# Recommender tower: tables split through PSUM, pack loads by half batch, second layer in fp32r

### What is the reference?

```python
e = jnp.stack([tbl_0[ids[:, 0]], ..., tbl_26[ids[:, 26]]], axis=1)      # (2048, 27, 128)
interactions = jnp.einsum('bfd,bgd->bfg', e, e).reshape(B, F * F)
z = jnp.concatenate([r_bottom_mlp_out, interactions[:, TRIL_IDX]], axis=1)  # 128 + 351
h = jnp.concatenate([z, r_bottom_mlp_out], axis=1)                      # 607
h = jnp.maximum(h @ W_top1 + b_top1, 0.0)                               # 512
h = jnp.maximum(h @ W_top2 + b_top2, 0.0)                               # 256
y = h @ W_top3                                                          # 1
```

### What does the change do?

The even tile's packs are no longer loaded ahead of the odd tile's store, except in the last half; both tiles' packs come in one set of transfers, each over both tiles, behind the odd tile's store. The second layer uses three fp32r matmuls for each fp32 one, on a high and a low part of its weights and of the first layer's output; the first layer's bias is now one more row of its weights, and its output shares the buffers of the first layer's input. The third layer takes the samples as weights and gives a column of results for each tile; all results are transposed and stored at the end, not half by half. In the first half TensorE copies the high part of each table into the gram banks by an identity matrix, in pieces of up to 512 columns, and VectorE subtracts that copy from the staged table. The staging buffers are others: one is the second slot of the gathered rows, so the gathers of tile 1 wait for the tables that use it. The row ids of the gathers lie in ten slots, not sixteen.

```diff
+        def load_packs_of_half(eng, h):
+            both = grams[2 * h:2 * h + 2].rearrange("t s f g n -> (t s) f g n")
+            for f, g, n, c, k in PACKS:
+                eng.dma_start(packed[k:k + n, c, :].rearrange("k (s n) -> k s n", s=2 * QUADS),
+                              both[:, f, g:g + n, :].rearrange("s k n -> k s n")).then_inc(packs_loaded[c], 16)
...
                 store(2 * h)
-                if h:
+                if h == 0:
+                    load_w2(0)
+                if h + 1 == HALVES:
                     sp.wait_ge(packed_split, CH * h)
-                load_packs(sp, 2 * h, PACKS, packs_loaded)
+                    load_packs(sp, 2 * h, PACKS, packs_loaded)
...
                 store(2 * h + 1)
-                load_packs(sp, 2 * h + 1, PACKS if h + 1 < HALVES else SP_PACKS, packs_loaded)
-            sp.wait_ge(y_stored, 16 * HALVES)
+                if h + 1 == HALVES:
+                    load_packs(sp, 2 * h + 1, SP_PACKS, packs_loaded)
+                else:
+                    if h:
+                        sp.wait_ge(packed_split, CH * h)
+                    else:
+                        sp.wait_ge(w2_split, 1)
+                    load_packs_of_half(sp, h)
+            is_freed(sp, "y", 0)
+            sp.dma_start(out_v[0], y_rows[0:HALVES, :].rearrange("m (s b) -> m s b", s=QUADS)).then_inc(y_stored, 16)
+            sp.wait_ge(y_stored, 32)
...
             for t in range(TILES):
+                if t == 1:
+                    pool.wait_ge(table_lo, SPLIT_BY[max(n for n, to in enumerate(STAGE_OF) if to == 2)])
...
+            def copy_hi(pieces):
+                for p in pieces:
+                    n, a, count = PIECES[p]
+                    at = CHUNK_AT[TABLE_ORDER[n]] + a
+                    pe.wait_ge(table_hi, n + 1)
+                    if p >= 2:
+                        pe.wait_ge(table_lo, p - 1)
+                    nc.tensor.matmul(hi_banks[0:K, p % 2, 0:count * D], ident_hi, tab_hi[0:K, at:at + count, :].rearrange("p c d -> p (c d)"),
+                                     start=True, stop=True).then_inc(hi_copied, 1)
...
                 for c in range(chunks):
+                    if h == 0 and c == chunks - 2 and j + 1 < len(TWOS):
+                        copy_hi(PIECES_OF[j + 1][:2])
...
-                        last = nc.tensor.matmul(out, w2[:, c, m * P:(m + 1) * P], h1[:, c, :], start=(c == 0), stop=(c == M1 - 1))
+                        cols, at = slice(m * P, (m + 1) * P), H1_AT[c]
+                        nc.tensor.matmul(out, w2_hi[:, c, cols], x_hi[:, at, :], start=(c == 0), stop=False)
+                        nc.tensor.matmul(out, w2_hi[:, c, cols], x_lo[:, at, :], start=False, stop=False)
+                        last = nc.tensor.matmul(out, w2_lo[:, c, cols], x_hi[:, at, :], start=False, stop=(c == M1 - 1))
...
-                    last = nc.tensor.matmul(out, w3[:, c:c + 1], h2[:, c, :], start=(c == 0), stop=(c == M2 - 1))
+                    for t in range(HALF // P):
+                        last = nc.tensor.matmul(out[:, t:t + 1], h2[:, c, t * P:(t + 1) * P], w3[:, c:c + 1],
+                                                start=(c == 0 and t == 0), stop=(c == M2 - 1), skip_group_check=True)
...
-            def split_table(n):
+            def split_piece(p):
+                n, a, count = PIECES[p]
                 i = TABLE_ORDER[n]
-                rows = slice(CHUNK_AT[i], CHUNK_AT[i] + CHUNKS[i])
-                dve.wait_ge(table_hi, n + 1)
-                nc.vector.tensor_tensor(tab_lo[0:K, rows, :].rearrange("p c d -> p (c d)"), stage[n % STAGE][0:K, 0:CHUNKS[i] * D],
-                                        tab_hi[0:K, rows, :].rearrange("p c d -> p (c d)").bitcast(F32), ALU.subtract).then_inc(table_lo, 1)
+                rows = slice(CHUNK_AT[i] + a, CHUNK_AT[i] + a + count)
+                dve.wait_ge(hi_copied, p + 1)
+                nc.vector.tensor_tensor(tab_lo[0:K, rows, :].rearrange("p c d -> p (c d)"), stage[STAGE_OF[n]][0:K, a * D:(a + count) * D],
+                                        hi_banks[0:K, p % 2, 0:count * D], ALU.subtract).then_inc(table_lo, 1)
...
+            def split_h1(h):
+                for b in range(M1 // 2):
+                    at = H1_AT[2 * b]
+                    dve.wait_ge(h1_hi_ready, h * (M1 // 2) + b + 1)
+                    nc.vector.scalar_tensor_tensor(out=x_lo[:, at:at + 2, :].rearrange("p m n -> p (m n)"), in0=bank("mlp1", h, b), scalar=0.0,
+                                                   in1=x_hi[:, at:at + 2, :].bitcast(F32).rearrange("p m n -> p (m n)"),
+                                                   op0=ALU.max, op1=ALU.subtract).then_inc(freeing("mlp1", h, b), 1)
```

More of the change, by code:

```diff
@@ L22 @@
 TILE_SLOTS = 2
-STAGE = 3
+ID_SLOTS = 10
+STAGE_OF = [0, 1, 2, 1, 2, 0, 1, 0, 1, 0]
 def table_chunks(rows):
@@ L50, in dlrm_tower @@
     X_ORDER = [CH] + list(reversed(range(CH)))
-    X_ROWS = PAIR_ROWS + [D]
+    ONES = -(-PAIR_ROWS[-1] // QS) * QS
+    X_ROWS = PAIR_ROWS[:-1] + [ONES + 1, D]
     PACKS = []
@@ L83, in dlrm_tower @@
     TABLE_ORDER = [i for two, _, _ in TWOS for i in two]
+    PIECES = [(n, a, min(BANK // D, CHUNKS[i] - a)) for n, i in enumerate(TABLE_ORDER) for a in range(0, CHUNKS[i], BANK // D)]
+    SPLIT_BY = [len([1 for x, _, _ in PIECES if x <= n]) for n in range(NSEL)]
+    PIECES_OF = [[p for p, (n, _, _) in enumerate(PIECES) if TABLE_ORDER[n] in two] for two, _, _ in TWOS]
     SETS = [TWOS] + [FOURS] * (HALVES - 1)
@@ L145, in dlrm_tower @@
     take_mlp(HALVES - 1, "mlp1", "mlp2", "mlp3")
+    take("y", 0)
     ids_v = ids.rearrange("(n p) f -> p n f", p=P)
     bottom_v = bottom.rearrange("(m b p) d -> m p b d", b=HALF // P, p=P)
-    out_v = out.rearrange("(m s t b) one -> m t s (b one)", s=QUADS, t=2, b=QS)
+    out_v = out.rearrange("(m s t b) one -> t m s (b one)", s=QUADS, t=2, b=QS)
     grams = nc.dram_tensor("grams", [TILES, QUADS, NF, NG, QS], F32, kind="Internal").ap()
@@ L176, in dlrm_tower @@
-        b1 = sb("b1", [P, M1])
-        b2 = sb("b2", [P, M2])
-        h1 = sb("h1", [P, M1, HALF])
+        w2_hi = sb("w2_hi", [P, M1, H2], F32R)
+        w2_lo = sb("w2_lo", [P, M1, H2], F32R)
+        small = sb("small", [P, 2 * M2])
+        w3, b2 = small[:, 0:M2], small[:, M2:2 * M2]
         h2 = sb("h2", [P, M2, HALF])
+        y = row_id[:, 0:TILES].bitcast(F32)
+        y_rows = misc[0:TILES, CH * HALF:CH * HALF + P]
         packed = misc[:, 0:CH * HALF].rearrange("p (c n) -> p c n", c=CH)
@@ L181, in dlrm_tower @@
         bot = misc[:, CH * HALF:(CH + 1) * HALF].rearrange("p (b d) -> p b d", d=D)
[L182 to L188, removed]
@@ L189, in dlrm_tower @@
-        w1_raw = [h1[:, :, :].rearrange("p m n -> p (m n)").rearrange("p (c n) -> p c n", n=H1),
-                  h2[:, :, :].rearrange("p (o m) n -> p o (m n)", o=1)]
-        w1_bot = [packed[:, 0:2, :].rearrange("p c n -> p (c n)"), h2[:, :, :].rearrange("p m n -> p (m n)")]
+        PAIRS_AT, ODD_AT, H1_AT = 2, M1 + 1, [3, 4, 1, 2]
+        stage = [misc, inter[:, :, :].rearrange("p c n -> p (c n)"), emb[:, 1, :, :].rearrange("p f d -> p (f d)")]
+        assert max(CHUNKS) * D <= min(COLS * QS, NGA * D) and D * (HALF // P) == HALF and CH == 3 and len(TABLE_ORDER) == len(STAGE_OF)
@@ L193, in dlrm_tower @@
+        assert all(CHUNKS[i] * D <= (CH + 1) * HALF for n, i in enumerate(TABLE_ORDER) if STAGE_OF[n] == 0)
+        wide = [packed[:, 0:2, :].rearrange("p c n -> p (c n)"), h2[:, :, :].rearrange("p m n -> p (m n)")]
+        W1_ORDER = [2, 0, 1]
+        W1_WIDE = [0, 1, 1]
+        w2_raw = [wide[1 - half].rearrange("p (c n) -> p c n", n=H2) for half in range(2)]
+        ident_hi = tab_lo[0:K, CHUNK_AT[TABLE_ORDER[-1]] + CHUNKS[TABLE_ORDER[-1]] - 1, 0:K]
+        assert K <= D
         work = ctx.enter_context(nc.psum_tensor("work", [P, BANKS, BANK], F32))
@@ L195, in dlrm_tower @@
         gram = ctx.enter_context(nc.psum_tensor("gram", [P, 2, SPAN, SIDE], F32))
-        ids_loaded = [sem("ids_loaded_first"), sem("ids_loaded_rest")]
+        hi_banks = gram[:, :, :, :].rearrange("p n q c -> p n (q c)")
+        ids_loaded = [sem("ids_loaded_first"), sem("ids_loaded_second"), sem("ids_loaded_rest")]
         ids_bc_first = [sem(f"ids_bc_first_{j}") for j in range(len(TWOS))]
@@ L204, in dlrm_tower @@
         gram_zeroed = sem("gram_zeroed")
-        table_staged = [sem(f"table_staged_{i}") for i in range(STAGE)]
+        table_staged = [sem(f"table_staged_{i}") for i in range(1 + max(STAGE_OF))]
         table_hi = sem("table_hi")
         table_lo = sem("table_lo")
+        ident_hi_ready = sem("ident_hi_ready")
+        hi_copied = sem("hi_copied")
         w1_bot_loaded = sem("w1_bot_loaded")
-        w1_loaded = sem("w1_loaded")
+        w1_loaded = [sem(f"w1_loaded_{c}") for c in range(CH)]
+        w2_loaded = [sem(f"w2_loaded_{half}") for half in range(2)]
         w1_bot_summed = sem("w1_bot_summed")
@@ L212, in dlrm_tower @@
         w1_split = sem("w1_split")
```

(119 more changed lines are left out.)

64 lines of the change are left out of this document (28 added, 36 removed).

### What did one profiled run look like?

The page is one execution under the profiler, slowest core; times in us unless marked ns, Lnnn a source line. Parts: engine busy times, 40 slices in busy tenths (PEclk is TensorE's granted clock), DMA queues, the critical chain, the costliest instruction groups (busy, mean ns, idle before and its releaser), DMA issues.

```text
span 633.5 us, 10201 instructions
## 1 busy us (share of the span) xinstructions
PE 402.7 (64%) x4224; PEld 367.7 (58%) x4224; DVE 235.6 (37%) x300; ACT 137.7 (22%) x268; POOL 267.0 (42%) x283
## 2 busy tenths in 40 slices
PE   1754654946379381992729835495646948379956
PEld 1643643936279281992729735495536937279845
DVE  4963360922238040560407404092131813138100
ACT  2321220113023030321211221221302303023422
POOL 6876564074702736045540637207271173700010
PEclk9885675976779786896959968699686987779998
DMA  8941722131211422113211413114131141210120
GB/s 205 230 126 42 244 71 56 22 133 52 66 42 27 133 55 63 31 54 105 65 49 34 124 34 78 40 30 138 40 69 45 20 133 51 68 35 9 28 40 3
DMA packets 47255, 45.76 MB, mean 72 GB/s; under 512 B 35089, under 2 KB 37927, under 8 KB 46314
## 3 DMA queue, kind: packets, MB, share of 16 engines
q1 hardware_dynamic: 35608, 26.10, 16.0%
q0 software_dynamic: 8864, 17.87, 10.5%
q10 hardware_dynamic: 2738, 1.15, 0.7%
HBM read 39.52 MB, written 5.55 MB: 71 GB/s over the span
## 4 chain that ended last, share of the span: by engine, by line
PE 51%; issue 23%; another core or an unknown queue 12%; ACT 4%; DVE 4%; DMA 3%; SPq 2%; ACTq 1%; DVEq 0%
PE work L342 23%; PE gram L371 14%; PE work L354 4%; DVE onehot L482 3%; PE work L396 2%; PE work L398 2%; PE work L411 2%; PE work L397 2%; DMA inter<-in_tbl 2%; SPq L251 2%; ACT embT L451 1%; ACT embT L558 1%; PE work L419 1%; DVE tab_lo L467 1%
## 5 line engine op out<-in xcount | busy, mean ns | idle before, releaser
L314 POOL DMA_INDIRECT emb<-in_tbl,ids_all x272 | 263.5, 969 | 290.1 <-PE work L354 205.9
L482 DVE TENSOR_TENSOR onehot<-ids_bc,row_idf 125x1024 fp32r<-125x1024 int32 (+2 forms) x232 | 198.0, 921 | 196.9 <-PE work L342 177.3
L371 PE MATMUL gram<-embT 128*54 128x52 f32 x2048 | 102.9, 262 | 175.6 <-issue 143.0
L371 PEld LDWEIGHTS gram<-embT 128*54 128x54 f32 x2048 | 90.8, 178 | 191.9 <-issue 174.2
L342 PE MATMUL work<-onehot,tab_hi 125*128 125x256 f32 x672 | 175.1, 299 | 36.0 <-DVE onehot L482 28.6
L342 PE MATMUL work<-onehot,tab_lo 125*128 125x256 f32 x672 | 169.7, 291 | 0.0
L342 PEld LDWEIGHTS work<-onehot,tab_hi 125*128 125x128 f32 x672 | 134.1, 200 | 42.5 <-issue 23.3
L342 PEld LDWEIGHTS work<-onehot,tab_lo 125*128 125x128 f32 x672 | 134.5, 200 | 0.0
L558 ACT COPY embT<-work 128x512 f32<-128x512 f32 (+1 forms) x41 | 30.3, 794 | 227.8 <-remote 120.9
L507 DVE TENSOR_TENSOR x_lo<-misc,x_hi 128x256 fp32r<-128x256 f32 (+1 forms) x24 | 8.8, 417 | 129.5 <-ACT x_hi L578 113.9
L396 PE MATMUL work<-x_hi,w_hi 128*128 128x256 f32 (+1 forms) x128 | 37.9, 296 | 10.5 <-DVE x_lo L507 8.4
(11 more groups left out here) (33 smaller groups left out, 130.5 us busy)
## 6 DMA issues: line engine op xcount, KB each, us to landing
ids_bc<-in_sel_ids SPq DMA_DIRECT2D x7, 1280.0 KB
grams<-inter SPq DMA_DIRECT2D x64, 84.5 KB
emb<-in_tbl,ids_all POOLq DMA_INDIRECT x272
inter<-in_tbl SPq DMA_DIRECT2D x3, 448.0 KB
h<-in_tbl SPq DMA_DIRECT2D x3, 448.0 KB
ids_bc<-in_sel_ids SPq DMA_DIRECT2D x4, 256.0 KB, 5.6
misc<-in_bottom SPq DMA_DIRECT2D x8, 128.0 KB
misc<-in_tbl SPq DMA_DIRECT2D x2, 448.0 KB
```

Source lines behind the costliest of these rows:

```text
L314: pool.indirect_dma_start(out=emb[:, t % TILE_SLOTS, f, :], out_offset=None, in_=gather_tables[f], in_offset=bass.IndirectOffsetOnAxis(ap= ...
L371: last = nc.tensor.matmul(gram[side * SIDE:side * SIDE + TWO * NF, n % 2, q, 0:COLS], two.rearrange("d s f -> d (s f)"), two[:, :, 0:NG], ...
L482: nc.vector.tensor_tensor(onehot[0:k, at % RING, 0:width], ids_bc[0:k, four[0]:four[-1] + 1, :].rearrange("p i n -> p (i n)"), row_idf[0:k ...
```

### How fast was the old version?

| | |
|---|---|
| time, median of 3 runs | 637.23 us (637.17 to 642.18) |
| time of the profiled execution | 635.7 us |
| span of the profiled execution | 633.5 us |
| TensorE busy with matmuls | 402.7 us (64%) |
| TensorE weight loads (overlap the matmuls) | 367.7 us (58%) |
| GpSimd busy | 267.0 us (42%) |
| VectorE busy | 235.6 us (37%) |
| ScalarE busy | 137.7 us (22%) |
| chain that ended last: TensorE | 51% |
| chain that ended last: "issue" | 23% |
| chain that ended last: "another core or an unknown queue" | 12% |
| mean granted TensorE clock | 0.801 |

### What was predicted before the run?

The prediction took stalls of TensorE's instruction stream, not any engine's mean load, to set the end. Sum: 637 - 112 (crawl) + 35 (give-back) - 4 (second layer) + 4 (copies, transpose) = 560 us, range 525 to 608.

### Faster or slower?

The edit cost 1.5% of the run time.

The changed kernel takes 648.47 us (median of 10 runs, 645.15 to 649.97) and the kernel before 637.66 us (10 runs beside it): ratio of their runs 1.0146, 95% interval 1.0109 to 1.0183, so it is slower by about 1.5%. The span of the profiled execution is 648.0 us instead of 633.5 us; these two differ by 14.5 us, the medians by 10.8 us. TensorE is busy for 415.1 us (64% of the span), and "issue" still takes 22% of the chain that ended last.

A forecast was written before the change was run, and what follows sets the result against it.

The forecast's parts named there:

- The crawl comes from the packs: Seven halves: TensorE's crawl of about 16 us follows SyncE's even-tile pack transfers and goes with them, up to 112 us gained.
- The packs starve TensorE's instruction supply: TensorE in the crawl: many small pack transfers starve its instruction supply where it uses instructions fastest; no size of its own.
- Give-back of 5 us in each half for larger pack transfers: Gram products: double-size packs issue more slowly and push the row-id load into them, about 5 us a half, 35 us lost.
- The second layer in fp32r: Second layer: 24 matmuls at 0.12 us take 2.9 us instead of 3.46 us, 4 us gained over eight halves.
- Copies and transpose at the end: TensorE's table copies and the result's transpose at the end: perhaps 4 us lost.
- The way to slower: Pack issues double to 33 us, delaying extraction; row-id stall falls into products; with slower table split 645 us; slower 0.07.

### Why was the prediction wrong?

The prediction was 560 us, the time 648.47 us against 637.66 us before. Nothing was gained, since the stall that the change was to remove comes with GpSimd's gathers and not with the pack transfers; and about 14 us were lost in the first half (between the profiled executions; the medians differ by 10.8 us).

**Main cause of the slowdown.** In the first half the split of the tables into high and low parts went from ScalarE and VectorE alone to a chain that also needs TensorE, and TensorE's signals can come late while GpSimd's indirect gathers run. A copy that TensorE's records have at 18.00 us released VectorE at 26.87 us, after the last gather of the first tile. That delayed the tables behind it and, through the staging buffer that is also the second tile's row buffer, the second tile's gathers, from 26.73 to 40.21 us. The second half began 14.0 us later, and the time of a half (75.9 us against 75.8 us) and of the end (70.2 us against 70.4 us) did not change. With the copies alone taken out, the kernel took 636.04 us, 1.0031 times the time of the kernel before instead of 1.0146, and the second half began 10.6 us earlier than with them. With the second tile's gathers delayed to 41 us in the kernel before, and nothing else, it took 647.28 us (1.0207 times). With the copies kept and the gathers freed from the staging buffer, the split stood still for 26 us under the gathers, and the time was 656.1 us (1.0222 times). So the copies cost time either way. Without them the second tile's gathers, which still waited for the borrowed buffer, started 4.9 us and the second half 3.5 us later than before; whether that is the remaining 0.3% was not tried.

**The crawl comes from the packs (the step that failed; 112 us expected, none gained).** The prediction saw TensorE crawl for about 16 us in each half, one matmul every 0.7 to 2.1 us, beside SyncE's pack transfers, and took one for the cause of the other. The packs did go away from there, and the crawl stayed (252.6 to 269.8 us in one half). With the gathers of the later tiles left out, a half took 41.5 us instead of 75.9 us and the kernel 414.45 us, with all packs in place; with direct transfers of the same size in place of the gathers it took 418.44 us. The trace of before had the answer: the gathers start when the row transposes free their buffers, TensorE crawls or stands behind them at two places in each half, and the last half, with the even tile's packs still beside the products (28 issues in 11.42 us) and no gathers, has none: 128 gram records in 3.42 us. The early packs and the gathers both follow the middle of the half, so their coincidence proved nothing; the place where one occurs without the other decides.

**The packs starve TensorE's instruction supply.** This too does not hold. Instructions come in blocks on queues of their own; the larger one, by its size TensorE's (8,686 of the 10,288 instructions in the profile), has 34 packets and 0.56 MB, 16.5 KB each. In the changed kernel none lands on it from 248 to 268 us, but the crawl ends at 269.81 us and the next block moves only near 271.1 us, while TensorE is already at full pace; in the kernel before the crawl ends at 254.72 us and the block moves near 258.8 us. So TensorE left the crawl with instructions that it already had. The Trainium skill, "Runtime: NRT & Kernel Launch", section "Instruction fetch mechanics", says that blocks of 16 KiB are fetched ahead and that crossing one is mostly hidden; the trace agrees on the size, and that the crawl is no wait for a block.

**Give-back of 5 us in each half for larger pack transfers (35 us).** Not there. Twenty-eight transfers over both tiles went out in 12.2 us, against 10.6 to 11.7 us for 28 of one tile under the selects before. The other stall, which the prediction put down to the row-id load (8.69 us in one half), came with the even tile's gathers: without the later gathers it was gone while the row-id load stayed.

**The second layer in fp32r (4 us).** At full pace the matmuls went as reckoned: 16 of them after the first in one half took from 298.85 to 300.76 us, 0.12 us each, so 24 would take 2.9 us instead of 3.46 us. But the last of the 24 started only at 304.61 us, already slowed under the gathers; TensorE then stood until 312.60 us, 1.3 us after the last gather. So time saved here is waited away, and the halves did not get shorter (75.9 and 75.8 us).

**Copies and transpose at the end (4 us lost).** The sign was right and the size was not: the end took 70.2 us against 70.4 us before, and the first half 14.0 us more. The term counted the copies as a few microseconds of work, and not that the split would wait for TensorE under the gathers. This is the second step that failed.

**The way to slower.** It was named as packs that take 33 us. They took 12.2 us. A slower table split was named beside it, without a mechanism or a price; the slowdown came from there, so 645 us lies near the measured time by luck.

### What carries over to other kernels?

Before a stall is put down to what runs beside it, look for a stretch where the one occurs without the other; here the last half, without gathers, and the odd tile's packs, without a crawl, had it in the trace. Where one engine is held up while another's transfers run, time saved inside that window is waited away: here the second layer's faster matmuls gained nothing. A new dependence on the held engine can cost the rest of the window, however small the work itself: two copies of under 1 us held the table split for 9 us, and for 26 us with a longer run of gathers. Keep such a dependence out of chains that others wait for, and don't let a borrowed buffer tie two such chains together. A transfer is not only its bytes: as many packets and bytes on the same queue, sent without indices and from rows that lie together, took a third off the time of this kernel.

### What did the runs show of the hardware that was not expected?

- Beside seventeen indirect gathers back to back, one every 1.25 us and 0.95 us of GpSimd each, TensorE fell in the steady halves to one or a few matmuls every 0.7 to 2.1 us, or stood still, from 7 to 12 us after the first gather until about 3 us after the last. In the first half of the kernel before it did not: 130 matmuls ran between 12.73 and 39.70 us, at a mean granted clock of 0.94, beside gathers that began at 2.79 us. So the gathers are needed for the crawl, but they are not enough. Beside direct transfers of equal size on the same queue, 8,864 packets and 17.87 MB in both, TensorE did not crawl. The Trainium skill, "DMA: Bandwidth & Descriptors", section "SWDGE vs HWDGE vs iDMA", has both kinds of transfer from GpSimd go by software descriptors; the trace agrees, since both stand under the software queue. So that alone does not explain the crawl. Index form, scattered rows and length of the burst (21 us against 8.98 us) were not separated, and the mechanism stays open.
- A finished matmul's signal can reach the engine that waits for it late in such a window: 8.9 us after the record's start in the changed kernel (18.00 to 26.87 us), 26.4 us with early gathers (19.74 to 46.11 us). Whether the result or only the signal was late is not known.
- Without the crawls TensorE's granted clock is 1.00 over a half, its higher level (2.4 GHz); with them the mean is 0.80, between that and the lower one (1.2 GHz).
